# Windowed attention: the inverse of the softmax sums made by one reciprocal of VectorE, in place of a logarithm and an exponential of ScalarE

**Profile.** The page is one execution under the profiler, slowest core; times in us unless marked ns, Lnnn a source line. Parts: engine busy times, 40 slices in busy tenths (PEclk is TensorE's granted clock), DMA queues, the critical chain, the costliest instruction groups (busy, mean ns, idle before and its releaser), DMA issues.

```text
span 3260.7 us, 41015 instructions
## 1 busy us (share of the span) xinstructions
PE 2644.0 (81%) x15734; PEld 1719.3 (53%) x15734; DVE 2101.6 (64%) x3991; ACT 1346.3 (41%) x2383; POOL 716.3 (22%) x629
## 2 busy tenths in 40 slices
PE   5788897883668677989788788868978989778888
PEld 1266664452466323666555458548845555444544
DVE  6987787878997689878787675552164242552331
ACT  5533336862441364333377665130033343333342
POOL 3700002229690145000022147010020000100100
PEclk8999998995897689989878888669979999889999
DMA  3000001110000000000111110006500000000000
GB/s 145 0 1 1 1 1 39 40 30 0 1 1 32 1 0 1 1 1 1 62 40 39 44 35 1 1 0 202 154 1 2 1 1 1 7 1 1 1 1 7
DMA packets 51924, 73.18 MB, mean 22 GB/s; under 512 B 5776, under 2 KB 41360, under 8 KB 51088
## 3 DMA queue, kind: packets, MB, share of 16 engines
q1 hardware_dynamic: 51728, 70.56, 7.2%
HBM read 52.32 MB, written 1.44 MB: 16 GB/s over the span
## 4 chain that ended last, share of the span: by engine, by line
PE 41%; DVE 16%; issue 3%; ACT 3%; POOL 1%; DMA 0%; SPq 0%; DVEq 0%; ACTq 0%
PE ps L108 38%; PE ps L111 3%; DVE wide_q L138 3%; DVE conv L135 2%; DVE state L141 2%; DVE stats L153 1%; POOL rstd L129 1%; DVE x L129 1%; DVE outT L144 1%; DVE stream_b L132 1%; ACT probs L121 1%; DVE long L135 0%; DMA turned<-conv 0%; DVE turned L129 0%; DVE ps L129 0%
## 5 line engine op out<-in xcount | busy, mean ns | idle before, releaser
L108 PEld LDWEIGHTS ps<-held_ffn,hidden 128*128 128x128 f32 x2304 | 299.3, 192 | 155.3 <-issue 114.0
L132 POOL TENSOR_SCALAR shifted<-moments 128x4 f32<-128x4 f32 x68 | 20.1, 296 | 1592.4 <-DVE moments L156 1592.4
L121 ACT ACTIVATE grown<-ps,bias_grown 128x512 f32<-128x512 f32 x288 | 197.9, 687 | 335.6 <-PE ps L108 322.1
L108 PE MATMUL ps<-held_ffn,hidden 128*128 128x128 f32 x2304 | 307.6, 277 | 18.3 <-DVE hidden L135 17.7
L135 DVE SCALAR_TENSOR_TENSOR conv<-conv_in,held_l1a,conv 128x512 f32<-128x512 f32 x288 | 229.3, 806 | 47.0 <-ACT conv L121 39.7
L129 POOL TENSOR_TENSOR long<-long,product 128x512 f32<-128x512 f32 x136 | 205.5, 1537 | 58.2 <-ACT product L121 53.9
L135 DVE SCALAR_TENSOR_TENSOR hidden<-ps,bias_kept,grown 128x512 f32<-128x512 f32 x288 | 212.3, 746 | 4.7
L132 DVE TENSOR_SCALAR grown<-grown,bias_fallen 128x512 f32<-128x512 f32 x288 | 140.3, 488 | 94.9 <-ACT grown L121 91.7
L129 POOL TENSOR_TENSOR part<-state,c_rows 128x512 f32<-128x512 f32 x128 | 162.0, 1294 | 90.6 <-issue 53.1
L129 POOL TENSOR_TENSOR qk<-conv,held_const 128x512 f32<-128x512 f32 x64 | 93.6, 1464 | 357.6 <-DVE conv L135 357.6
L138 DVE TENSOR_REDUCE wide_q<-ps 128x4 f32<-128x512 f32 (+1 forms) x128 | 114.7, 954 | 81.9 <-PE ps L108 81.9
(11 more groups left out here) (441 smaller groups left out, 5782.9 us busy)
## 6 DMA issues: line engine op xcount, KB each, us to landing
ring<-lags SPq DMA_DIRECT2D x64, 512.0 KB, 4.6
turned<-conv SPq DMA_DIRECT2D x256, 64.0 KB, 2.0
held_ffn<-in_ffn SPq DMA_DIRECT2D x1, 4690.0 KB, 19.0
held_l1a<-in_l1a SPq DMA_DIRECT2D x2, 2120.0 KB, 15.9
held_l3f<-in_l3f SPq DMA_DIRECT2D x1, 2824.0 KB, 12.7
held_rows<-in_rows SPq DMA_DIRECT2D x1, 1044.5 KB, 8.3
out<-x SPq DMA_DIRECT2D x4, 256.0 KB, 2.6
held_const<-in_const SPq DMA_DIRECT2D x1, 785.0 KB, 4.6
```

Of the source, the lines that this page charges most:

```text
L108: return self.sent(self.real.matmul(out, lhsT, rhs, **kw), cost, 0.15)
L121: return self.sent(self.real.activation(out, a, func, **kw), cost)
L132: return self.vector(self.real.tensor_scalar(out, a, p, q, *ops), columns(out))
```

**Timings so far.**

| | before |
|---|---|
| median of 3 runs | 3262.01 us (3260.65 to 3265.35) |
| the profiled execution's own time | 3262.01 us |
| its span in the trace | 3260.7 us |
| PE, PEld | 2644.0 us (81%), 1719.3 us (53%) |
| DVE | 2101.6 us (64%) |
| ACT | 1346.3 us (41%) |
| POOL | 716.3 us (22%) |

**Task.**

```python
def _L1_attn_a_ref(x, Wq, bq, Wk, bk, Wv, bv, cqw, cqb, ckw, ckb, cvw, cvb, Wo, bo):
    # NUM_HEADS 16, D_HEAD 64, WINDOW 64, SCALE = 64 ** -0.5
    ...
    q, k, v = dwconv(x @ Wq.T + bq), dwconv(x @ Wk.T + bk), dwconv(x @ Wv.T + bv)
    q, k = _rotary(q, k, S)
    q = _l2norm(q)
    k = _l2norm(k)
    scores = jnp.einsum('bhqd,bhkd->bhqk', q, k) * SCALE
    allowed = (j <= i) & (i - j < WINDOW)
    scores = jnp.where(allowed[None, None], scores, -jnp.inf)
    attn = jax.nn.softmax(scores, axis=-1)
    out = jnp.einsum('bhqk,bhkd->bhqd', attn, v)
    return out @ Wo.T + bo
```

**Change tried.** The two ScalarE operations that make `inverse` from the sums (a logarithm, then an exponential of its negative) and the semaphore between them are gone, and with them `invert`. VectorE's `norm` makes it instead with one `reciprocal` that reads the sums in PSUM, and then multiplies as before. The program builder, which costs the reciprocal by its general rule, orders the instructions anew.

```diff
-              "k_log k_root v_copied cosed sined rotated scaled scores exps mixed sum_log inverse normed out kept "
+              "k_log k_root v_copied cosed sined rotated scaled scores exps mixed inverse normed out kept "
...
-        def invert(u):
-
-            yield act.wait_ge(s.mixed, u + 1)
-            if u >= 2:
-                yield act.wait_ge(s.normed, u - 1)
-            act.activation(b.inverse[:, u % 2, :], st.ps(3)[:, 0:T], ACT.Ln).then_inc(s.sum_log)
-            yield act.wait_ge(s.sum_log, u + 1)
-            act.activation(b.inverse[:, u % 2, :], b.inverse[:, u % 2, :], ACT.Exp, scale=-1.0).then_inc(s.inverse)
-
...
             if more:
                 yield from copy(3 * g + 3)
                 yield from copy(3 * g + 4)
-            yield from invert(2 * g)
-            if more:
                 yield from square(g + 1, 0)
             yield from exps(2 * g + 1)
             if more:
                 yield from copy(3 * g + 5)
                 yield from square(g + 1, 1)
                 yield from roots(g + 1)
-            yield from invert(2 * g + 1)
-            if more:
                 yield from keep_v(g + 1)
...
         def norm(u):
             g, q = part(u)
             yield ve.wait_ge(s.mixed, u + 1)
+            if u >= 2:
+                yield ve.wait_ge(s.normed, u - 1)
+            ve.reciprocal(b.inverse[:, u % 2, :], st.ps(3)[:, 0:T]).then_inc(s.inverse)
             yield ve.wait_ge(s.inverse, u + 1)
             if g >= 2:
                 yield ve.wait_ge(s.out, g - 1)
             ve.tensor_tensor(b.oT[:, g % 2, q * T:q * T + T], st.ps(2)[:, 0:T], b.inverse[:, u % 2, :], ALU.mult
                              ).then_inc(s.normed)
```

**Predicted.** DVE was taken as the tightest engine of the first stage and little looser in the second; growth of 40 us and 27 us, 67 in all, gave 3329 us, between 3298 and 3355 in 8 of 10 cases, slower 0.95.

**Effect.** Slower: a run takes 1.2% more time than it did.

| | before | after |
|---|---|---|
| median, 4 runs each | 3262.76 us (3260.65 to 3265.35) | 3299.23 us (3297.91 to 3311.21) |
| the profiled execution's own time | 3262.01 us | 3306.04 us |
| its span | 3260.7 us | 3304.7 us |
| DVE busy | 2101.6 us | 2184.0 us |
| ACT busy | 1346.3 us | 1310.7 us |

The kernel after is slower: ratio 1.0121, 95% interval 1.0102 to 1.0140, 36 us. The profiled execution is some 7 us above the median of its kernel, so the differences between the two traces (44.0 us) are a little larger than that of the medians.

What follows compares the result with a forecast made beforehand.

Steps and rivals of the forecast that it cites:

- DVE as the limit, and ACT's freedom worth little: Layer's two stages: DVE tightest in the first (164.78 of 200.00 us), little looser in the second; freeing ACT gains little.
- The reciprocal at 1.74 us: DVE's reciprocal of 256 columns: 6.2 ns per column gives about 1.74 us; 64 add 111 us, 56 in each stage.
- What comes back, part one: DVE's 20 waits for ACT's inverse, 30.5 us, go, though waiting for the sums partly stays; otherwise the end moves 81 us.
- What comes back, part two: Builder's reordering, taking the reciprocal for 0.43 us: may add some waits or remove some; no size given.
- 40 us in the first stage and 27 in the second, 67 in all, 3329 us: Growth taken for the layer's two stages, above 21 and 5 us if all DVE idle time could be filled.
- The other side: Rival on DVE: reciprocal costs 0.42 us like the multiplication, kernel about 3245 us; faster by over 0.2% given 0.03.
- The clock: PE's granted clock, named only for the second stage: 0.85, with PE busy 191.49 of 223.60 us; no term.

**Why the direction and the reciprocal's price were right, and the size was not.**

The main cause of the growth is the reciprocal's time on DVE, the tightest engine of the layer (busy 207.0 of 232.1 us in the first stage). With a 0.42 us copy in place of each 1.75 us reciprocal (which leaves the division out), and nothing else changed, the changed kernel took 3244.5 us. With the reciprocals it takes 3299.2 us, and with a second reciprocal in each unit 3407.7 us, 108.5 us more for 112 us of work. The kernel before took 3262.8 us.

**DVE as the limit, and ACT's freedom worth little.** Right. With 64 reciprocals added and the order of before kept, the kernel took 3358.6 us with the logarithm and exponential still on ACT and 3359.4 us without them; the intervals leave room for some 17 us either way.

**The reciprocal at 1.74 us, by its time per column at 2 and 64 columns.** Right: 1.75 us, a rise of (1750 - 162) / 254 = 6.3 ns for each column, where the multiplication takes 0.42 us for all 256. The Trainium skill, "VectorE: DVE Perf Modes", section "Walkthrough: the 8-slice pipeline in each mode", says that a reciprocal is a divide iterated in the hardware, with a repeat count of 8. The trace agrees that it costs several times an ordinary pass, 1.75 us against 0.42; it does not show the count.

**What comes back, part one: DVE's 30 us of waiting for ACT, so that 111 us of work would move the end by 81 if nothing else gave.** Wrong. With the old order kept and the pair on ACT gone, the kernel grew by 3.0% (2.5% to 3.5%), about 100 us. The wait for ACT went, but it was traded for others: DVE waited for the sums instead (10.1 us in the old order, 14.1 in the changed kernel), and PE waited for DVE's product, 86.7 us in the old order against 22.4 before. In this kernel the long reciprocal stands between a result of PE and the PE work that needs it, so it delays both engines in turn.

**What comes back, part two: the builder's new order, named in the prediction without a price.** This is the term that was mis-sized: the sum puts it at nothing. The new order alone takes the ratio to before from 1.030 to 1.0121, about 60 us with reciprocals, and it gives 34 us with copies in their place. With reciprocals most of it lies in the layer: its two stages took 518.3 us with the reciprocals added in the old order and the pair kept, 511.0 without the pair, and 474.4 in the changed kernel. PE's wait for the product falls from 86.7 to 41.7 us with it, and DVE's idle time in the two stages from 73.3 to 54.7 us. The old order has pairs of norms close together (a short gap of 3.6 us and a long one of some 14 by turns in the first stage), the new one spreads them (mostly 6.4 to 9.9 us) with convolution steps between. That the spacing is what does it was read from the traces and not run by itself. DVE is also busy 16.1 us less over the whole span for the same instructions; in the stages 26 of its operations are lengthened beyond 1.2 us beside POOL's against 29, too few to explain that.

**40 us in the first stage and 27 in the second, 67 in all, 3329 us.** The stages grew by 32.1 and 17.8 us, and the rest of the span shrank by 5.9 us; the medians differ by 36 us. The 40 and 27 were chosen between bounds and not worked out from the waits: of the 30.5 us of waiting for ACT, 25.2 lay in the first stage. The measured 3299 us lie inside the range of 3298 to 3355 by one microsecond, and that is luck: too much was taken back for the wait for ACT, nothing for the order, and the two errors partly cancel.

**The other side, a reciprocal as cheap as a multiplication, at 3245 us.** Its condition did not hold, but its price did: with the copy of 0.42 us the kernel took 3244.5 us. For another reason, though: the new order brings the kernel below the one before, since the same copies in the old order took 3278.6 us.

**The clock.** The prediction names it only for the second stage and gives it no term. In the first stage the granted clock of PE was 0.97 before, 0.82 after and 0.85 in the old order; over both stages, with almost as many matmuls, PE was busy 359.4 us before, 398.4 after and 401.4 in the old order. So a longer PE time is part of both orders' growth and hardly of the difference between them. From 636 to 647 us of the changed kernel PE was granted 0.50, its lower level (1.2 of 2.4 GHz); just before, it had waited 0.94 us for DVE's product and 1.07 us for ACT. How much of the growth is the clock's and how much is waiting wasn't separated.

**Behind the layer.** The stretch from the end of the second stage to the last channel mix took 323.5 us before and 312.2 after, 326.6 and 309.6 us in the two kernels with reciprocals in the old order, and 353.5 us where the builder ordered by the reciprocal's true cost. In the first four PE is idle 66 to 68 us of it, and the difference is how long the matmuls keep PE busy: 260.1 us at a granted clock of 0.76 in the longest of them, 243.3 us at 0.81 in the shortest, with the same instructions in the same order. So some 15 us of what the new order seems to give, with reciprocals or with copies, can lie outside the layer and go with the clock. What sets the clock there stays open.

**What to carry to other kernels.**

Price a replacement by the columns of the operation on the engine that receives it, from another instance of the same operation in the trace: two sizes gave 1.74 us where 1.75 was measured. Where a program orders the instructions from a cost model, a changed operation is also a changed order of everything around it; run the new work in the old order before crediting or blaming the operation, and don't count on a truer cost to give a better order: here it made the layer's two stages 7 us shorter and the whole kernel 31 us longer. A wait that a change removes comes back only if the chain behind it gets shorter. Here the wait for ACT was replaced by waits for and of PE.

**What the runs showed of the hardware that was not expected.**

Operations of DVE and POOL can lengthen each other when both read SBUF. A convolution step on DVE took 0.74 us alone and 1.75 us when it started while POOL's multiplication ran. POOL's multiplication took 1.65 us when it started within DVE's `turned` operation, which kept its 0.68 us. A reciprocal that reads PSUM took 1.75 us beside POOL or not, and POOL's multiplication 1.26 us beside it. The Trainium skill, "GPSIMD Engine Reference", section "1. Specifications", says that GpSimd shares its SBUF interfaces with VectorE and contends with VectorE instructions that run in a 2-port perf mode or have two SBUF inputs. By that rule the convolution step, with `conv_in` and `conv` in SBUF, collides and the reciprocal does not, and the trace agrees. That collision accounts for about half of why 112 us of reciprocals raised DVE's busy time by only 82 us: the convolution steps and the two multiplications of `qk` take 16 us less in all.

The same matmuls in the same order kept PE busy 243.3 us in one kernel and 260.1 us in another, in a stretch behind the changed layer, at granted clocks of 0.81 and 0.76. A change in one layer can move the time of another by 17 us in this way.
